# State space product of the next tile moved behind the convolution, with the splits that feed it

### Which function is being tuned?

```python
h = s4d_kernel(log_dt, x, B, inv_A_real, A_imag, 1024)          # (64, 128, 1024): 2*Re(sum_n Cc * exp(dtA*l))
h = concat([cls_tok broadcast to (64, 1, 1024), h], axis=1)      # (64, 129, 1024)
h = h + s4_attn(layernorm(h))                                    # causal convolution with one kernel K, + D*u
h = h + ffn(layernorm(h))                                        # W_base, b_base, router with sparsemax, rank-16 experts
```

### What does the change do?

TensorE: u's product goes ahead of the sums with `t_sum` and gets a semaphore of its own, `u_mm`, on which ScalarE's copy to `u_y` now waits. The product for h1 of tile t+1 (`next_h1`) goes ahead of `feed_forward` 0, except in step 1. ScalarE: the high part of g goes ahead of h1's join, and the high part of q behind that of u. GpSimd: the low part of q is made in the preceding step, ahead of the powers, and the low part of g in the preceding step too, between g's sum and the low part of h2.

```diff
--- before.py
+++ after.py
@@ -198,7 +198,7 @@
                  "t_rev t_hi_s t_first_s t_split t_sum_s t_sum_hi_s t_sum_done lb_hi_s lb_done "
                  "w_mean w_cent cls_s h2_tr cum_blk w_tr w_hi_s w_lo_s ar_mean ar_cent ar_hi_s ar_done size_rest rest_done "
                  "angles waves turn_low power_done x_ps g_prod g_done g_hi_s g_split q_done q_hi_s q_split "
-                 "h1T h1_t h1hi h1lo h1cut h1go h1turn h1_sb mvar1 rs1 y_mm u_out u_added h2_s h2cut h2go h2turn h2_t h2hi h2lo mvar2 rs2 h2b "
+                 "h1T h1_t h1hi h1lo h1cut h1go h1turn h1_sb mvar1 rs1 y_mm u_mm u_out u_added h2_s h2cut h2go h2turn h2_t h2hi h2lo mvar2 rs2 h2b "
                  "ar_mm base0 gated hwT hw_split u_done u_hi_s u_split o_mm fin").split()
         S = {n: sem(n) for n in names}
         block = ctx.enter_context(nc.Block())
@@ -566,11 +566,6 @@
                     if n == 0:
                         pe.wait_ge(S["t_sum_hi_s"], 1)
                         pe.wait_ge(S["t_sum_done"], 1)
-                    for i in range(2):
-                        for x, out_block, at in ((2 + i, 4, 1 - i), (i, 6, 3 - i)):
-                            last = three(pe, p_a[:, out_block * P:(out_block + 2) * P], h1_hi[:, x, :], h1_lo[:, x, :],
-                                         t_sum_hi[:, at * P:(at + 2) * P], t_sum_lo[:, at * P:(at + 2) * P],
-                                         False, i == 1 and out_block == 6)
                     if n == 1:
                         pe.wait_ge(S["w_hi_s"], 7)
                         pe.wait_ge(S["w_lo_s"], 7)
@@ -578,6 +573,12 @@
                     for i in range(2):
                         last = three(pe, u_psum, u_hi[:, i * P:(i + 1) * P], u_lo[:, i * P:(i + 1) * P],
                                      t_hi[:, (4 - i) * P:(6 - i) * P], t_lo[:, (4 - i) * P:(6 - i) * P], i == 0, i == 1)
+                    last.then_inc(S["u_mm"], 1)
+                    for i in range(2):
+                        for x, out_block, at in ((2 + i, 4, 1 - i), (i, 6, 3 - i)):
+                            last = three(pe, p_a[:, out_block * P:(out_block + 2) * P], h1_hi[:, x, :], h1_lo[:, x, :],
+                                         t_sum_hi[:, at * P:(at + 2) * P], t_sum_lo[:, at * P:(at + 2) * P],
+                                         False, i == 1 and out_block == 6)
                     last.then_inc(S["y_mm"], 1)
                 if n == 0:
                     turn_w(4)
@@ -585,18 +586,14 @@
                     pe.wait_ge(S["w_hi_s"], NB)
                     pe.wait_ge(S["w_lo_s"], NB)
                     pe.wait_ge(S["ar_done"], 1)
+                if nxt and n != 1:
+                    next_h1(t, n)
                 if feed:
                     pe.wait_ge(S["h2hi"], t)
                     pe.wait_ge(S["h2lo"], t)
                     feed_forward(t, prv, 0, n)
-                if nxt:
-                    pe.wait_ge(S["u_out"], t + 1)
-                    pe.wait_ge(S["g_split"], t + 1)
-                    pe.wait_ge(S["q_split"], t + 1)
-                    for h in range(TH):
-                        g_of = [g[:, h, :, :].rearrange("p a c -> p (a c)") for g in (g_hi, g_lo)]
-                        last = three(pe, p_b[:, h * 512:(h + 1) * 512], q_hi[:, h, :], q_lo[:, h, :], *g_of, True, True)
-                    last.then_inc(S["h1T"], 1)
+                if n == 1:
+                    next_h1(t, n)
                 if n == 0:
                     pe.wait_ge(S["h2_s"], 2)
                     for k in range(NB):
@@ -617,6 +614,16 @@
                             pe.wait_ge(S["base0"], t)
                         three(pe, p_f[:, at:bank.stop], hw_hi[:, :], hw_lo[:, :], lb_hi[:, o], lb_lo[:, o], c == 0, True)\
                             .then_inc(S["o_mm"], 1)
+
+            def next_h1(t, n):
+
+                pe.wait_ge(S["u_out"], t + 1)
+                pe.wait_ge(S["g_split"], t + 1)
+                pe.wait_ge(S["q_split"], t + 1)
+                for h in range(TH):
+                    g_of = [g[:, h, :, :].rearrange("p a c -> p (a c)") for g in (g_hi, g_lo)]
+                    last = three(pe, p_b[:, h * 512:(h + 1) * 512], q_hi[:, h, :], q_lo[:, h, :], *g_of, True, True)
+                last.then_inc(S["h1T"], 1)
 
             def feed_forward(t, prv, c, n):
 
@@ -760,15 +767,13 @@
                 n = t if isinstance(t, int) else None
                 cur, feed, nxt = n is None or n <= TILES, n is None or n >= 1, n is None or n < TILES
                 more = n is None or n < TILES - 1
-                if n == 1:
-                    high_g(2)
+                if nxt and feed:
+                    high_g(t + 1)
                 if cur and feed:
                     act.wait_ge(S["h1turn"], 16 * t)
                     act.wait_ge(S["h2_s"], 2 * t)
                     act.activation(halves_of(h1[:, :]), h1_turned[:, :, :].rearrange("p (r k) c -> p r (k c)", r=2), ACT.Copy)\
                         .then_inc(S["h1_sb"], 1)
-                if nxt and (n is None or n >= 2):
-                    high_g(t + 1)
                 if n == 1:
                     waves(3, 2)
                 if more:
@@ -778,7 +783,7 @@
                     act.wait_ge(S["ar_cent"], 1)
                     act.activation(wa_hi[:, :, 0:AR], ar_raw, ACT.Copy).then_inc(S["ar_hi_s"], 1)
                 if cur:
-                    act.wait_ge(S["y_mm"], 2 * t + 2)
+                    act.wait_ge(S["u_mm"], t + 1)
                     if feed:
                         act.wait_ge(S["u_added"], t)
                     act.activation(u_y[:, :], u_psum, ACT.Copy).then_inc(S["u_out"], 1)
@@ -801,6 +806,8 @@
                         act.activation(h2_hi[:, par, :, :], h2_t[:, :, :], ACT.Copy).then_inc(S["h2hi"], 1)
                         high_w(5)
                     high_u(t + 1)
+                    if more and feed:
+                        high_q(t + 2)
                     part_h1(t + 1)
                     if n == 0:
                         high_w(6)
@@ -820,8 +827,8 @@
                         .then_inc(S["h2_t"], 1)
                     act.wait_ge(S["h2_t"], t + 1)
                     act.activation(h2_hi[:, par, :, :], h2_t[:, :, :], ACT.Copy).then_inc(S["h2hi"], 1)
-                if more:
-                    high_q(t + 2)
+                if n == 0:
+                    high_q(2)
 
             steps(act, step)
 
@@ -950,8 +957,6 @@
                 cur, feed, nxt = n is None or n <= TILES, n is None or n >= 1, n is None or n < TILES
                 more = n is None or n < TILES - 1
                 own.start()
-                if nxt and (n is None or n >= 2):
-                    low_q(t + 1)
                 if cur:
                     pool.wait_ge(S["mvar1"], t + 1)
                     if feed:
@@ -959,8 +964,6 @@
                     own(pool.tensor_tensor(v_eps[:, 0:1], mv1[:, 1:2], eps[:, :], ALU.add))
                     own.wait()
                     pool.tensor_tensor(rstd1[:, :], v_eps[:, 0:1], minus_half[:, :], ALU.pow).then_inc(S["rs1"], 1)
-                if nxt and (n is None or n >= 2):
-                    low_g(t + 1)
                 if n == 0:
                     pool.wait_ge(S["ar_hi_s"], 1)
                     pool.tensor_tensor(wa_lo[:, :, 0:AR], ar_raw, wa_hi[:, :, 0:AR].bitcast(F32), ALU.subtract).then_inc(S["ar_done"], 1)
@@ -983,6 +986,8 @@
                     if n == 0:
                         low_h2(0, 0)
                     low_u(t + 1)
+                if more and feed:
+                    low_q(t + 2)
                 if n == 0:
                     make_q(2, 0)
                     pool.wait_ge(S["angles"], 2)
@@ -995,6 +1000,7 @@
                     make_powers(t + 3, 1 - par, 1 if n == 1 else 0)
                 if more and n != 0:
                     make_g(t + 2)
+                    low_g(t + 2)
                 if cur and n != 0:
                     low_h2(t, par)
```

### What did one profiled run look like?

One profiled execution on the slowest core, in us unless ns is written; L12 is line 12 of the kernel. 1 busy time (PEld: TensorE's weight loads), 2 busy tenths in 40 slices (PEclk: granted clock), 3 DMA queues, 4 the chain that ended last, 5 costly groups with the idle time before them and its releaser, 6 DMA issues.

```text
span 1459.6 us, 26039 instructions
## 1 busy us (share of the span) xinstructions
PE 1420.9 (97%) x8487; PEld 1377.1 (94%) x8487; DVE 1060.1 (73%) x2401; ACT 976.8 (67%) x964; POOL 1086.7 (74%) x1275
## 2 busy tenths in 40 slices
PE   3899999999999999999999999999999999999998
PEld 3689999999999999999999999999999999999997
DVE  7888777777767777777776777777777777777753
ACT  8668776676676667667667666766766666676661
POOL 5878777777877877787787787778778778777851
PEclk8999999999999999999999999999999999999999
DMA  6033333333233333333323333333333333333232
GB/s 235 23 73 73 87 76 79 79 86 83 68 90 75 79 79 75 79 79 90 79 71 87 75 79 79 77 80 76 90 79 74 84 75 79 79 80 81 67 87 44
DMA packets 288985, 117.95 MB, mean 81 GB/s; under 512 B 269945, under 2 KB 278658, under 8 KB 288962
## 3 DMA queue, kind: packets, MB, share of 16 engines
q1 hardware_dynamic: 288962, 117.67, 33.1%
HBM read 16.71 MB, written 33.82 MB: 35 GB/s over the span
## 4 chain that ended last, share of the span: by engine, by line
PE 92%; DVE 4%; ACT 1%; issue 1%; DMA 1%; POOL 1%; DVEq 0%; SPq 0%; POOLq 0%
PE p_f L460 20%; PE p_f L461 20%; PE p_f L462 20%; PE p_a L460 7%; PE p_a L461 7%; PE p_a L462 7%; PE p_b L460 3%; PE p_b L462 3%; PE p_b L461 3%; PE p_a L484 2%; DVE h_halves L336 0%; PE p_b L631 0%; DVE wa_lo L1143 0%; DVE h_t L332 0%; DMA h_turned<-h_halves 0%
## 5 line engine op out<-in xcount | busy, mean ns | idle before, releaser
L460 PE MATMUL p_f<-wa_hi,h_hi 128*128 128x386 f32 (+1 forms) x1560 | 535.9, 344 | 2.4 <-issue 2.4
L461 PE MATMUL p_f<-wa_lo,h_hi 128*128 128x386 f32 (+1 forms) x1560 | 529.9, 340 | 0.0
L462 PE MATMUL p_f<-wa_hi,h_lo 128*128 128x386 f32 (+1 forms) x1560 | 529.3, 339 | 0.0
L460 PEld LDWEIGHTS p_f<-wa_hi,h_hi 128*128 128x128 f32 x1560 | 295.1, 189 | 8.3 <-issue 2.9
L461 PEld LDWEIGHTS p_f<-wa_lo,h_hi 128*128 128x128 f32 x1560 | 294.8, 189 | 3.1
L462 PEld LDWEIGHTS p_f<-wa_hi,h_lo 128*128 128x128 f32 x1560 | 293.6, 188 | 0.0
L1173 DVE BATCH_NORM_STATS2 st<-h 128x6 f32<-128x512 f32 x260 | 167.3, 686 | 122.3 <-ACT h L768 115.4
L793 ACT ACTIVATE h_t<-h 128x2048 uint16<-128x2048 uint16 x64 | 122.4, 1913 | 160.9 <-DVE h L1241 160.9
L919 POOL TENSOR_TENSOR g_a<-g_a,g_b 128x1024 f32<-128x1024 f32 x64 | 154.3, 2410 | 58.1 <-DVE g_b L1188 58.1
L938 POOL TENSOR_TENSOR h_lo<-h_t,h_hi 128x1024 fp32r<-128x1024 f32 x65 | 156.3, 2405 | 13.9 <-ACT h_hi L822 13.9
L768 ACT ACTIVATE h<-h_turned 128x2048 uint16<-128x2048 uint16 x64 | 163.3, 2551 | 1.7 <-DMA h_turned<-h_halves 1.7
(11 more groups left out here) (220 smaller groups left out, 3125.5 us busy)
## 6 DMA issues: line engine op xcount, KB each, us to landing
out<-res SPq DMA_DIRECT2D x129, 256.0 KB, 3.0
x_in<-in_x SPq DMA_DIRECT2D x64, 128.0 KB, 2.1
early<-in_w_base SPq DMA_DIRECT2D x4, 512.0 KB, 9.5
h_bias<-in_w_base SPq DMA_DIRECT2D x2, 512.0 KB, 6.2
res<-in_w_base SPq DMA_DIRECT2D x2, 512.0 KB, 8.0
h_turned<-h_halves SPq DMA_TRANSPOSE x64, 3.7
h_turned<-h_t SPq DMA_TRANSPOSE x64, 3.7
biases<-in_biases SPq DMA_DIRECT2D x1, 552.0 KB, 11.6
```

What stands on the lines that cost most here:

```text
L460: pe.matmul(o, x_hi, y_hi, start=start, stop=False)
L461: pe.matmul(o, x_hi, y_lo, start=False, stop=False)
L462: return pe.matmul(o, x_lo, y_hi, start=False, stop=stop)
```

### How fast was the old version?

| what | value |
|---|---|
| median of 3 runs | 1463.5 us (1462.69 to 1464.06) |
| profiled execution: its time, its span | 1461.4 us, 1459.6 us |
| TensorE matmul busy | 1420.9 us, 97% |
| TensorE weight loads busy | 1377.1 us, 94% |
| VectorE, ScalarE, GpSimd busy | 1060.1, 976.8, 1086.7 us (73%, 67%, 74%) |
| mean granted clock | 0.993 |
| chain that ended last, by engine | PE 92%, DVE 4%, the others 1% each |

### Faster or slower?

The edit cost 1.2% of the run time.

The changed kernel takes 1479.95 us (median of 4 runs, 1479.5 to 1480.21) where the kernel before takes 1463.1 us (4 runs, 1461.98 to 1464.06). The ratio is 1.0119, with a 95% interval of 1.0107 to 1.0132: 1.2% slower. The profiled execution has a span of 1478.0 us at a mean granted clock of 0.992 (before 1459.6 us and 0.993).

The account below looks back on a forecast made before the run. TensorE, busy 573.87 of 574 us in steady steps, was taken as the limit. Waits of 5 us plus 3 us for the sizes less 2 us at the start made 6 us, 1469.5 us; predicted 1469 us, range 1461 to 1482 us.

Parts of the forecast that it names:

- a steady step has nothing to win: Steady steps: TensorE is busy for 573.87 of 574 us, so a shorter step has no idle time to take from.
- from the end of g's sum to that of h2's low part: Steady step, ScalarE and GpSimd: g's sum ends at 733.06, h2's low part at about 739.0, where before it ended at 735.43.
- the wait would be about 0.08 us a step: TensorE ahead of `feed_forward` 0, for h2's low part: about 0.08 us in each of some 61 steps, 5 us.
- the copy of u's product stays in time: ScalarE: h1's join, no longer than before and moved by about 2 us, still ends before the sums do.
- the sizes in steps 2 and 3 would cost some 3 us: VectorE's remaining sizes, 1792 wide, an estimated 2.1 us, delay g's products, g's sum and TensorE: some 3 us in all.
- the start would win 1 to 2 us: First steps, TensorE: the product for h1 of step 0 may start 1 to 2 us sooner, entered as 2 us.

### Why was the prediction wrong?

The main cause of the slowdown is the low part of h2. It ends 0.15 us after TensorE would load the first weights of the feed-forward (727.52, where the loads before it stand 0.23 us apart and the next would be at 727.14 + 0.23 = 727.37), and the load starts another 0.25 us later, at 727.77. So it goes in each of steps 5 to 60, which the program runs as a loop; the steps ahead of them and behind them are written out one by one. The late part closes a circle of waits: from the transpose of hw on TensorE to the end of g's sum 5.81 us, through g's high part, g's low part and h2's low part 5.93 us, to the feed-forward's first product 0.26 us, and from there to the next transpose 9.67 us. That is one step of 21.67 us cut at four points, so its sum proves nothing; it says what stands on the circle. The steady step was 21.66 us, where it was 21.44 us with TensorE the limit. Two runs show that this circle sets it. With h1's product added to it (put back behind the feed-forward's first block, the rest as changed) the step grew by 1.38 us, where the product takes 1.40 us. With h2's low part made on VectorE instead, and every other part of the change kept, the kernel took 1463.45 us against 1463.31 us before.

Point by point:

- That a steady step has nothing to win, as TensorE was busy for 573.87 of 574 us: this held within 0.03 us. With h2's low part on VectorE the step was 21.41 us, and the kernel no faster than before.
- That from the end of g's sum to that of h2's low part it would take 5.83 us, about 5.94 with hand-overs, and that this is the tie that breaks: this held, in the mechanism and in the number, 5.93 us. With h1's product put back behind the feed-forward's first block the same chain made TensorE wait 1.33 us at a time, and the kernel took 1568.59 us, since the circle was longer by that product.
- That the wait would be about 0.08 us a step, 5 us in all: this is the step that failed. The wait cost 0.22 us against the step of before (0.25 us against that of the same kernel without it), 11.8 us over 54 steps of the trace. The forecast took about 0.1 us for all the hand-overs together and let the feed-forward's weight load follow h2's low part at once. The last hand-over alone, from GpSimd's end at 727.52 to the weight load at 727.77, is 0.25 us. In step 61, which is written out, h2's low part ended as late, 0.17 us after the load was due (1377.31 against 1376.91 + 0.23), but the load followed it by 0.06 us, and that step took 21.42 us. With 0.07 us in the program's loop too, the step would by estimate be 21.66 - 0.18 = 21.48 us, 0.04 us above the kernel before, where the forecast had 0.08 us. Two smaller errors offset each other in part. The forecast took the start of u's copy for the end of the convolution, at 737.8, but in the kernel before the feed-forward's first product starts at 737.67 already, as the row below shows, so the weights were wanted some 0.15 us sooner than at 739.0. And it counted the lateness of a weight load in full: the load came 0.40 us late, the step grew by 0.25 us.

```profile
737.67 0.34 PE L460 MATMUL p_f<-wa_hi,h_hi 128*128 128x386 f32 x1
```

- That the copy of u's product stays in time: this held in the steady steps (copied at 725.70, wanted at about 726.09) and failed in steps 2 to 4, where TensorE waited 2.8 us for it and before not at all. In steps 3 and 4 g's sum is 2 us late, g's high part stands ahead of h1's join, and the copy stands behind both.
- That the sizes in steps 2 and 3 would cost some 3 us: this held, 2.9 us in the two steps behind them. With the sizes at the very end of steps 2 and 3, the same two steps were 2.5 us shorter.
- That the start would win 1 to 2 us: this failed. The product for h1 in step 0 started at 54.1 us where it had started at 54.0, and by step 2 the changed kernel was 0.4 us behind. Another 1.5 us went in steps 5 and 6, where the kernel before took 21.33 and 20.77 us and the changed one 21.91 and 21.68; no term stood for them, and they were not taken apart.

So the forecast of 6 us is made of 5 + 3 - 2, where the traces show 11.8 + 2.9 + 0.4 and 1.5 us more, 16.6 us. The direction and the mechanism were right; the size of the steady wait and the gain at the start were not.

One part of the circle also shows how GpSimd and VectorE meet. The changed kernel makes q's low part just when VectorE starts its phases, and the first operation of these had a median of 730 ns over its 62 calls, against 216 ns before.

```profile
713.97 0.74 POOL L933 TENSOR_TENSOR q_lo<-q_a,q_hi 128x256 fp32r<-128x256 f32 x1
```
```profile
714.05 0.73 DVE L1164 TENSOR_TENSOR turn_f<-planes_t,powers 128x64 f32<-128x64 f32 x1
```

By the Trainium skill's page "SBUF — State Buffer", section "Who interferes with whom", a VectorE instruction with two SBUF inputs contends with a GpSimd instruction that reads SBUF, and the order of issue decides which of them blocks. The trace agrees here, where GpSimd came first and VectorE ended 0.07 us behind it, and in the run with the sizes behind g's products, where VectorE came first and g's sum took 4.11 us instead of 2.40. The 0.5 us adds nothing to the circle: from the transpose of hw to the end of g's sum it took 5.81 us, and 5.82 us in the kernel before (727.24 to 733.06).

### What carries over to other kernels?

Where the limiting engine is busy all the time, reordering the others has next to nothing to win (0.03 us of a step of 21.44 us here) and may lose; price it by the circle of waits it closes (from an instruction around to the same one in the next step), and compare its length with the step, rather than by any one wait. If the circle comes within 0.3 us of the step, count every hand-over at what the trace has for that very place, in the steps that the program runs as a loop (0.25 us here, and 0.07 us in the same place of the steps written out), and multiply the shortfall by the steps before calling it nothing. A part that is moved ahead on an engine moves another one back: name the one behind it, and ask whether a second engine with idle time at that moment can take it.

### What did the runs show of the hardware?

- Hand-overs from GpSimd to a weight load of TensorE were 0.25 us (727.52 to 727.77) and 0.24 us (726.76 to 727.00, with h1's product behind the feed-forward's first block) for h2's low part, and 0.07 us (733.26 to 733.33, in the kernel before with only TensorE's order changed) for g's low part. The one for h2's low part was 0.23 to 0.26 us in all 56 steps of the changed kernel's loop and 0.06 to 0.07 us in steps 2 to 4 and 61, written out; the one for g's low part was 0.06 to 0.08 us in the loop too. Behind the wait for h2's low part stands one for `fin`, whose value the loop works out from the step number; whether that makes the difference was not tried.
- A wait of under half a microsecond between products hardly shows in TensorE's busy time: 15.4 us more busy for the same 8487 instructions, in a run 16.85 us longer.
- The product of 1792 columns on VectorE lengthened a GpSimd operation of 2.40 us to 4.11 us where the two lay side by side for 1.86 us (109.08 to 110.94), and to 2.98 us where they did for 0.72 us (112.61 to 113.33); VectorE's own operation, which had come first, took 2.02 and 2.08 us. With GpSimd first, h2's low part on VectorE had a median of 1.81 us, where it took 1.21 us at best.
